# Spreading the first small loads of a fused conditional-sequence kernel over three DMA queues

## What was changed

The integers move from ScalarE's queue to the second place of SyncE's queue and get a semaphore of their own. The columns and the angles move to GpSimd's queue, ahead of its other work. ScalarE's queue keeps the first weights. VectorE waits for the integers before the masks, for the columns before the selected bias, and for the angles before their first use.

```diff
--- before.py
+++ after.py
@@ -238,7 +238,8 @@
         ra, rb, rc, res = (by_tokens(t) for t in (hn, ht, h1a, h1b))
 
 
-        ld_cond = sem("ld_cond")
+        ld_int = sem("ld_int")
+        ld_ang = sem("ld_ang")
         ld_col = sem("ld_col")
         ld_xf0 = sem("ld_xf0")
         ld_wl0 = sem("ld_wl0")
@@ -357,6 +358,7 @@
         @block.sync
         def _(sp):
             sp.dma_start(xf[:, 0:GT], x_feat[:, 0:GT]).then_inc(ld_xf0, 16)
+            sp.dma_start(intb[:], ints.partition_broadcast(P)).then_inc(ld_int, 16)
             sp.dma_start(xf[:, GT:], x_feat[:, GT:]).then_inc(ld_xf1, 16)
             sp.dma_start(wl0[:, 4:9, :], w_l0[:, 4:9, :]).then_inc(ld_wl0b, 16)
             sp.dma_start(wsm[:], w_small).then_inc(ld_small, 16)
@@ -396,6 +398,9 @@
         @block.gpsimd
         def _(pool):
             V = nc.gpsimd
+            pool.dma_start(colt[:], cols).then_inc(ld_col, 16)
+            pool.dma_start(angb[:], angles.partition_broadcast(P)).then_inc(ld_ang, 16)
+
             def inverse_root(k, n, sl):
 
                 pool.wait_ge(var_ready, k)
@@ -420,9 +425,6 @@
         def _(act):
             A_ = nc.scalar.activation
             act.dma_start(wl0[:, 0:4, :], w_l0[:, 0:4, :]).then_inc(ld_wl0, 16)
-            act.dma_start(intb[:], ints.partition_broadcast(P)).then_inc(ld_cond, 16)
-            act.dma_start(colt[:], cols).then_inc(ld_col, 16)
-            act.dma_start(angb[:], angles.partition_broadcast(P)).then_inc(ld_cond, 16)
 
             def bring_in(func):
                 A_(table_in[:, 1:2], table_in[:, 0:1], func)
@@ -583,13 +585,13 @@
             V.memset(warm, 0.0).then_inc(warm_set, 1)
             V.memset(gT[A:A + 1, :], 1.0).then_inc(gT_one, 1)
             V.memset(gated[:, P:P + 1], 0.0).then_inc(out_gated, 1)
-            dve.wait_ge(ld_cond, 32)
-            dve.wait_ge(ld_col, 16)
+            dve.wait_ge(ld_int, 16)
 
             for c in range(3):
                 ins = V.tensor_scalar(msk[:, :, c], intb[:, 0, :], float(c), None, ALU.is_equal)
             ins.then_inc(msk_ready, 1)
             dve.wait_ge(msk_ready, 1)
+            dve.wait_ge(ld_col, 16)
             link(V.tensor_scalar(l0_b2[:], msk[:, :, 0], col(C_L0B2), None, ALU.mult))
             link(V.scalar_tensor_tensor(l0_b2[:], msk[:, :, 1], col(C_L0B2 + 1), l0_b2[:], ALU.mult, ALU.add))
             link(V.scalar_tensor_tensor(l0_b2[:], msk[:, :, 2], col(C_L0B2 + 2), l0_b2[:], ALU.mult, ALU.add))
@@ -640,6 +642,7 @@
             link(V.tensor_tensor(domf[:, 5, :], domf[:, 0, :], domf[:, 1, :], ALU.add))
             V.tensor_tensor(domain[:], domf[:, 4, :], domf[:, 5, :], ALU.add).then_inc(domain_ready, 1)
 
+            dve.wait_ge(ld_ang, 16)
             V.tensor_scalar(ang0[:, 0:2, :], angb[:], PI / 2, None, ALU.add)
             link(V.tensor_copy(ang0[:, 2:4, :], angb[:]))
             link(V.tensor_scalar(turns[:], ang0[:], 1 / (2 * PI), None, ALU.mult))
```

## What the kernel has to compute

```python
x = _L0_cond_ref(x, itok_B_0_2, ...)      # one of three MLPs, chosen by an integer per sample
x = _L1_cond_ref(x, itok_B_6_14, ...)     # styled norm, router, top 2 of 8 experts
x = _L2_cond_ref(x, itok_B_0_15, ...)     # low-rank adapter, one of 16 experts per sample
x = _L3_cond_ref(x, condB_theta, condB_phi)   # rotation of feature quadruples by two angles

# L0, cut
out_nr  = _gelu(x @ w1_nr + b1_nr) @ w2_nr + b2_nr
out_tsr = _gelu(x @ w1_tsr + b1_tsr) @ w2_tsr + b2_tsr
out_sr  = _gelu(_gelu(x @ w1_sr + b1_sr) @ w2_sr + b2_sr) @ w3_sr + b3_sr
c = condition[:, None, None]
y = x + jnp.where(c == 0, out_nr, jnp.where(c == 1, out_tsr, jnp.where(c == 2, out_sr, 0)))
return (y - mu) * jax.lax.rsqrt(var + EPS) * gamma + beta

# L1, cut
se = subj_emb[subject_ids]
hyp = jax.nn.relu(se @ hyp_w1 + hyp_b1) @ hyp_w2 + hyp_b2
sty = jax.nn.relu(hyp @ sty_w1 + sty_b1) @ sty_w2 + sty_b2
h = h_norm * gamma[:, None, :] + beta[:, None, :]
hid = jax.nn.relu(jnp.einsum('nd,edf->nef', h_flat, exp_w1) + exp_b1)
eout = jnp.einsum('nef,efd->ned', hid, exp_w2) + exp_b2
return x + jnp.einsum('ned,ne->nd', eout, combine)
```

## Where the time went without the edit

| | us |
|---|---|
| three runs | 160.60, 160.62, 159.81 |
| median | 160.6 |
| the profiled execution | 159.61 |
| its span in the trace | 157.5 |
| TensorE busy | 143.0 (91%) |
| VectorE busy | 124.6 (79%) |
| ScalarE busy | 86.6 (55%) |
| GpSimd busy | 10.4 (7%) |

### Its profile

How to read it: one execution, slowest core, us unless ns; L and a number is a source line. 1 busy time by engine, 2 the same in 40 slices (tenths; PEclk the granted TensorE clock), 3 DMA queues, 4 the chain that set the end, 5 groups by cost and what they waited for, 6 DMA issues and landing times.

```text
span 157.5 us, 2191 instructions
## 1 busy us (share of the span) xinstructions
PE 143.0 (91%) x684; PEld 110.8 (70%) x684; DVE 124.6 (79%) x333; ACT 86.6 (55%) x113; POOL 10.4 (7%) x18
## 2 busy tenths in 40 slices
PE   7999999899989499999999999999999999999800
PEld 7444699688968268888888888888888888656500
DVE  3049487977699997699699698896996998955994
ACT  3085389614232576755956767587577577740100
POOL 0000000422560000000000000000000000000220
PEclk9999999957999999999999999999999999999955
DMA  4799800000000641630040030030020210000012
GB/s 134 278 406 441 370 6 0 0 0 0 4 0 3 228 174 49 228 120 18 0 133 0 0 133 0 0 133 0 30 103 0 96 37 0 0 0 4 2 67 67
DMA packets 3816, 12.85 MB, mean 82 GB/s; under 512 B 824, under 2 KB 1232, under 8 KB 3424
## 3 DMA queue, kind: packets, MB, share of 16 engines
q1 hardware_dynamic: 3088, 12.20, 20.6%
q10 hardware_dynamic: 720, 0.55, 1.2%
HBM read 12.18 MB, written 0.57 MB: 81 GB/s over the span
## 4 chain that ended last, share of the span: by engine, by line
PE 70%; DVE 19%; issue 4%; DMA 3%; POOL 2%; ACT 1%; DVEq 0%; POOLq 0%
PE pair L1083 8%; PE pair L1085 8%; PE pair L1084 8%; PE pair L1072 8%; PE pair L1075 7%; PE pair L1073 7%; PE pair L964 5%; PE pair L985 3%; DMA wl<-w_l 3%; DVE branch L935 3%; DVE n_st L678 2%; PE pair L972 2%; POOL n_inv L402 2%; PE pair L983 1%; DVE x L818 1%
## 5 line engine op out<-in xcount | busy, mean ns | idle before, releaser
L502 ACT ACTIVATE w2m<-pair,bias 128x1024 f32<-128x1024 f32 x28 | 31.3, 1116 | 25.3 <-PE pair L1075 24.5
L731 DVE TENSOR_TENSOR hidl<-w2m,hidh 128x1024 fp32r<-128x1024 f32 x28 | 34.3, 1224 | 7.8 <-ACT hidh L506 7.3
L1072 PE MATMUL pair<-hsh,w1h 128*128 128x512 f32 x56 | 22.6, 404 | 1.6 <-ACT hidh L506 1.6
L1083 PE MATMUL pair<-hidh,w2h 128*128 128x512 f32 x56 | 22.3, 398 | 0.8 <-DVE hidl L731 0.8
L1075 PE MATMUL pair<-hsl,w1h 128*128 128x512 f32 x56 | 22.2, 397 | 0.0
L1084 PE MATMUL pair<-hidh,w2l 128*128 128x512 f32 x56 | 22.0, 392 | 0.0
L1085 PE MATMUL pair<-hidl,w2h 128*128 128x512 f32 x56 | 22.0, 392 | 0.0
L1073 PE MATMUL pair<-hsh,w1l 128*128 128x512 f32 x56 | 21.9, 390 | 0.0
L402 POOL TENSOR_TENSOR n_inv<-n_v,expo 128x8 f32<-128x8 f32 (+1 forms) x5 | 6.9, 1387 | 139.9 <-DVE n_v L667 139.9
L506 ACT ACTIVATE hidh<-pair,bias 128x1024 fp32r<-128x1024 f32 x14 | 15.5, 1106 | 0.0
L1072 PEld LDWEIGHTS pair<-hsh,w1h 128*128 128x128 f32 x56 | 10.5, 188 | 4.3 <-ACT hidh L506 2.0
(11 more groups left out here) (170 smaller groups left out, 222.4 us busy)
## 6 DMA issues: line engine op xcount, KB each, us to landing
w1raw<-w SPq DMA_DIRECT2D x1, 2048.0 KB, 11.8
w2raw<-w SPq DMA_DIRECT2D x1, 2048.0 KB, 16.1
rot<-rot_all SPq DMA_DIRECT2D x1, 1536.0 KB, 6.7
hs<-gates_all SPq DMA_DIRECT2D x3, 512.0 KB, 3.6
gates<-gates_all SPq DMA_DIRECT2D x3, 512.0 KB, 3.6
wsm<-w_small SPq DMA_DIRECT2D x1, 730.0 KB, 7.2
xf<-x_feat SPq DMA_DIRECT2D x2, 256.0 KB, 4.3
hs<-gates_all SPq DMA_DIRECT2D x2, 256.0 KB, 3.3
```

The lines of the kernel that those rows point to most:

```text
L502: ins = A_(hid[c % NHID], src, ACT.Relu, bias=b)
L731: V.tensor_tensor(hidl[c % NBUF][:], hid[c % NHID], hidh[c % NBUF][:].bitcast(F32), ALU.subtract).then_inc(hid_lo, 1)
L1072: M(o, w1h[par][:, cs], flat(hsh, h), start=True, stop=False)
L1083: M(o, w2h[par][:, cs], hidh[i][:, half[h]], start=(c == 0), stop=False)
```

## Forecast, written ahead of the run

It took the kernel as bound first by the first weights, then by TensorE. Minus 0.3 us for the columns, plus 0 to 0.3 us for small packets, made 160.6 about 160.3 us; it put 160.2 us, range 159.2 to 161.3 us.

## On the chip

The edit cost 1.1% of the run time.

The changed kernel takes 161.87 us (median of 20 runs, 160.28 to 162.35). The kernel before, timed 20 times in all, takes 159.64 us (159.46 to 160.89). The medians differ by 2.23 us. Over all runs the ratio is 1.011, with a 95% interval of 1.0085 to 1.0136: slower by 1.1%. The profiled execution took 162.0 us, with a span of 160.0 us against 157.5 us before.

A forecast was written before the change was run, and what follows sets the result against it.

The forecast's parts named there:

- The expert weights, for which ScalarE waits until 20.30 us, are off the chain.: Second product's expert weights on SyncE's queue: claimed to lie outside the chain of waits; no cost counted for their delay.
- SyncE's later loads go one issue later: Loads behind the integers on SyncE's queue: claimed to be issued one issue later, with no cost counted.
- the moved descriptors carry no other bytes.: Loads of integers, columns and angles: claimed to move the same bytes as before from their new queues.
- The gain of 0.3 us for the columns: TensorE's fourth unit, held until ScalarE's first Gelu at 8.50 us: earlier columns claimed to save 0.3 us, the whole gain.
- VectorE's head start buys nothing.: VectorE's 3 to 4 us head start: claimed worthless, since TensorE turns to the style product only at 13.06 us.
- The forecast slow side: GpSimd's queue starts slowly, columns after 8.5 us, or first weights 0.5 to 1 us late: 161.4 us; slower by over 0.5%, 0.21.

## Afterwards

### Why the prediction was wrong

The prediction was 160.2 us, with a range up to 161.3 us, and no change as the likeliest outcome. The changed kernel took 161.87 us against 159.64 us.

**The main cause.** The change delays the last big load that ScalarE's sequence waits for early, the second product's expert weights, from 20.30 to 21.85 us, and at the same time lets TensorE run 1.08 us ahead. Both widen one gap: in its adapter products TensorE waits for ScalarE's first copies of their results, for 3.39 us instead of 0.76 us. At about 29.2 us, inside that idle time, its granted clock fell to the lower level and stayed there for 10.2 us, until about 39.4 us (in the kernel before for 6.8 us, from 30.8 to 37.6 us). The adapter products behind the gap took 5.33 us instead of 3.39 us. With the twelve spare products behind them, whose results nobody reads, they held the transposes of the normed tokens until 40.04 us, 3.6 us after VectorE had the tokens ready. Two runs show that this is the loss. With 14 more useless products put into the gap, and the weights just as late, the kernel took 159.04 us. With the first two experts' weights loaded ahead of the others, so that the gap never opened, it took 158.55 us. Every time of these two kernels was below the fastest of the changed kernel, 160.28 us, though they were taken on another occasion than its own, where the kernel before took 160.48 us.

**"The expert weights, for which ScalarE waits until 20.30 us, are off the chain."** This is the step that failed. The profile's chain of waits did run past them, but off the chain is not the same as harmless when later: the prediction did not follow what ScalarE does next. Eight microseconds on, the row of the adapter products said that TensorE already waited 0.76 us for the end of that very sequence, and the spare products behind them ended at 37.55 us, 0.03 us after the tokens that TensorE needs next. There was no slack left; a microsecond of delay there would be a microsecond of idle TensorE, and in the changed kernel a longer time at the lower clock came on top.

**"SyncE's later loads go one issue later", "the moved descriptors carry no other bytes."** One issue is 0.42 us on SyncE's queue. With the integers moved there and the columns and angles left on ScalarE's queue, the weights were 0.42 us later, as that sentence would have it. With the columns and angles on GpSimd's queue as well they were 1.55 us later. In that execution the first of the two big loads was issued 0.50 us later (4.15 instead of 3.65 us), its issue took 0.54 us longer (0.99 instead of 0.45 us), and the second one took 0.5 us longer from its issue to its landing (16.6 instead of 16.1 us). The bytes, which the prediction went by, were the same.

**The gain of 0.3 us for the columns.** Right in kind, too small: TensorE finished the eight units 1.08 us earlier. Of this 0.4 us come from the first weights, usable at 4.43 us instead of 4.83 us, which the prediction had ruled out as they were already first on their queue. In the four profiled kernels in which the integers no longer follow them on ScalarE's queue they were usable at 4.43 to 4.59 us, in the four others at 4.67 to 5.07 us. The other 0.7 us are the eight units themselves, 7.52 us instead of 8.23 us. The fourth unit's wait for the columns is a part of that. The rest is not explained: two early weight loads took 0.33 and 0.28 us before and 0.19 us after, but in the kernel with the filled gap, whose first stage is the same, two took 0.33 us again and the eight units 8.29 us. So the head start of 1.08 us is that of one execution: the three kernels with the whole change in them reached the adapter products at 25.04, 25.16 and 25.95 us.

**"VectorE's head start buys nothing."** Right. VectorE had its one-hot row, the start of the style products, at 8.1 us instead of 11.7 us, and TensorE took it up only after the eight units.

**The forecast slow side.** Late columns or late first weights, 161.4 us: neither came. The forecast time on that side was near the measured one by luck; the mechanism was another one.

**The time of before.** The prediction stood on three runs with a median of 160.6 us; over twenty it is 159.64 us, with five of them over 160.4 us. These upper times are no noise about one value. One source is late columns: in a profiled execution of the kernel before with only the expert loads cut into pieces, which took 160.88 us where most took 159.7 us, the columns came at 8.94 us and not at 7.76 us. No profiled execution with the columns moved up has this; ScalarE's first step with them starts at 6.67 us at the latest. Another is the clock: with only the columns and angles moved, to GpSimd's queue, an execution of 161.21 us had the columns at 6.37 us and the low clock for 10.2 us.

**What stays open.** Why the two moves together, of the integers to SyncE's queue and of the columns and angles to GpSimd's, delay the weights by 1.55 us, and each alone by 0.42 and 0.47 us, is not settled. The arrival times are those of one profiled execution each, though 21.85 and 21.75 us were seen in two kernels with both moves. The rate in the first microseconds does not settle it: between 5 and 8 us the core moved 0.61 MB with both moves and 0.89 MB before, but with GpSimd's queue alone it was 0.63 MB, with weights only 0.47 us late. With both moves the 64 packets of GpSimd's queue took 2.8% of sixteen engines' time in the first 30 us, about 0.8 us of the whole set. On where such packets go, the Trainium skill, "DMA: Bandwidth & Descriptors", section "SWDGE vs HWDGE vs iDMA", says that in each DMA engine the software-fed and the hardware-fed queues are separate and taken in turn; no run here shows that turn-taking, or that it is the reason. Nor can the runs say how much of the 2.5 us is due to idle time and how much to the clock in each execution, since the clock falls at another moment each time; the changed kernel's times spread over 2.1 us. The filler was tried in the changed kernel alone, so what it would give the kernel before is not known.

### What to carry to other kernels

Before moving small loads ahead of large ones, follow the last large load through the engine that consumes it, to the next place where the bottleneck engine waits for that engine, and read the slack there: here the wait of 0.76 us already in the profile meant that there was none. Making TensorE earlier and its helper later opened the same gap from both sides, and the low clock added to it. Where a helper needs only a first part of a large load, load that part first: without it the change lost 1.1%; with it on both sides, the changed kernel took 158.55 us against 159.69 us, a gain of 0.7%.

### What the runs showed of the hardware

The granted clock fell to half in every one of the eight profiles, between about 28.8 and 34.2 us (read from the granted clock by stretches of 1 us). In the changed kernel it fell at 29.2 us, in a gap of 3.39 us without work. With 14 spare products of 128 x 128 in that gap it fell at 34.2 us, although the record shows TensorE busy without a break from 26 us on. The Trainium skill, "TensorE: Matmul & The Clock Gate", section "Part 1: The HAM clock gate", says that the clock has two levels and that the lower one is the default, to which it falls back after idleness. The traces agree on the levels, 0.50 or 1.00 wherever it is steady, and the changed kernel's fall fits the rule. The fall at 34.2 us does not follow a stretch that the record shows as idle: in the eight microseconds before it the record has the spare products and 33-row adapter products back to back.

Small loads on GpSimd's queue went with slower big loads on SyncE's queue at the start. In the four profiled kernels that use GpSimd's queue for the columns and angles (16.5 KB) the core moved 203 to 233 GB/s between 5 and 8 us, in the four others 282 to 298 GB/s. The issue instruction of the first expert load took 0.99 to 2.00 us in the former and 0.44 to 0.67 us in the latter.
